# Expert results kept by lower and higher expert, and loaded once the slots that complete them are done

### What is the reference?

```python
x = x + attention(layernorm(x))
xf = layernorm(x)                                  # 4096 tokens of 128
gates = sigmoid(xf @ Wg)
vals, idx = top_k(gates, 2)                        # two experts for each token
vals = vals / vals.sum(axis=-1, keepdims=True)
shared = silu(xf @ Ws1) * (xf @ Ws3) @ Ws2
h = silu(einsum('td,edf->tef', xf, We1)) * einsum('td,edf->tef', xf, We3)
routed = einsum('tef,efd,te->td', h, We2, w)       # w: vals at idx, else 0
x = x + (shared + routed) / 3
```

### Which lines change?

The planes of y_tok no longer hold the best and the second expert's result of a token, but the lower- and the higher-numbered expert's. The routing works out for each token which of its two experts is lower, with four more operations on VectorE or six on GpSimd per batch. During slots 8 to 13 VectorE works out five points, as counts of finished slots: the end of the last expert but one (no lower expert is numbered higher), and for each batch the end of its rows of the last expert. SyncE reads them into registers, waits on the scatters' semaphores against those counts, loads the lower plane behind the first point, and two chunks of the higher plane behind each of the others. VectorE adds all chunks of the lower plane first, then those of the higher, and ScalarE issues the stores. In the last batch, the choice's last step comes before the copy of the counts. The diff, cut to its core:

```diff
+RING_SLOTS = -(-SLOTS // Y_RING) * Y_RING
...
+        then(dve, rt, nc.vector.tensor_tensor(rt.plane[:], rt.picked[:, 0, :], rt.picked[:, 1, :], ALU.is_lt))
+        then(dve, rt, nc.vector.tensor_scalar(rt.plane[:], rt.plane[:], float(B * S), None, ALU.mult))
+        then(dve, rt, nc.vector.tensor_tensor(result_row(rt, b, 0), rt.token_id[:, 0, tiles], rt.plane[:], ALU.add))
+        then(dve, rt, nc.vector.tensor_tensor(result_row(rt, b, 1), rt.token_id[:, 1, tiles], rt.plane[:], ALU.subtract))
+
+
+def result_row(rt, b, k):
+    return rt.token_row[:, TB * b:TB * b + TB, k, D + 1].bitcast(I32)
...
+    pool_then(pool, rt, nc.gpsimd.tensor_tensor(rt.plane[:], rt.picked[:, 1, :], rt.picked[:, 0, :], ALU.subtract))
+    pool_then(pool, rt, nc.gpsimd.tensor_scalar(rt.plane[:], rt.plane[:], 0.0, float(B * S), ALU.is_gt, ALU.mult))
+    pool_then(pool, rt, nc.gpsimd.tensor_tensor(rt.result_f[:, 0, :], rt.token_id[:, 0, tiles], rt.plane[:], ALU.add))
+    pool_then(pool, rt, nc.gpsimd.tensor_tensor(rt.result_f[:, 1, :], rt.token_id[:, 1, tiles], rt.plane[:], ALU.subtract))
+    for k in range(TOP):
+        pool_then(pool, rt, nc.gpsimd.tensor_copy(result_row(rt, b, k), rt.result_f[:, k, :]))
...
-        def load_results(eng, k):
+        def load_results(eng, k, chunks):
             src = rt.y_tok[B * S * k:B * S * k + B * S, :].rearrange("(p t) d -> p t d", t=T)
-            for i in range(Y_RING):
-                eng.wait_ge(y_stored[i], 16 * len(range(i, SLOTS, Y_RING)))
-            for c in range(CHUNKS):
+            for c in chunks:
                 eng.dma_start(routed[:, c, k, :, :], src[:, SC * c:SC * c + SC, :]).then_inc(routed_in[k][c], 16)
...
-            load_results(sp, 0)
-            for c in range(CHUNKS):
-                sp.wait_ge(final_done, c + 1)
-                sp.dma_start(out_tiles[:, SC * c:SC * c + SC, :], x_all[:, SC * c:SC * c + SC, :]).then_inc(stored, 16)
-            sp.wait_ge(stored, 16 * CHUNKS)
+
+            def wait_for_slots(point):
+                counts = nc.values_load_multi_w_load_instructions(
+                    due[0:1, Y_RING * point:Y_RING * point + Y_RING], engines=(mybir.EngineType.SP,), min_val=16, max_val=16 * RING_SLOTS // Y_RING)[1]
+                for i in range(Y_RING):
+                    sp.wait_ge(y_stored[i], counts[i])
+
+            sp.wait_ge(due_done, 1)
+            wait_for_slots(0)
+            load_results(sp, 0, range(CHUNKS))
+            for b in range(B):
+                wait_for_slots(1 + b)
+                load_results(sp, 1, range(2 * b, 2 * b + 2))
+            for i in range(Y_RING):
+                sp.wait_ge(y_stored[i], 16 * len(range(i, SLOTS, Y_RING)))
...
-                    then(dve, rt, nc.vector.tensor_copy(n_expert[:], ps_total))
+                    then(dve, rt, nc.vector.reduce_sum(n_expert[:], ps_total.rearrange("p (b e) -> p e b", b=B), AX))
+                    then(dve, rt, nc.vector.tensor_copy(in_last[:], ps_total.rearrange("p (b e) -> p b e", b=B)[:, :, NE - 1]))
...
+            def find_points(step):
+
+                if step == 0:
+                    then(dve, rt, nc.vector.tensor_tensor(last_before[:], rt.earlier[:, 0:B, 0:B], in_last[:].rearrange("p (a b) -> p a b", a=1).to_broadcast([P, B, B]), ALU.mult))
+                    then(dve, rt, nc.vector.reduce_sum(so_far[:], last_before[:], AX))
+                if step == 1:
+                    then(dve, rt, nc.vector.tensor_tensor(last_over[:], so_far[:].rearrange("p (b a) -> p b a", a=1).to_broadcast([P, B, T]),
+                                                 rt.tile_counts[:].rearrange("p (a t) -> p a t", a=1).to_broadcast([P, B, T]), ALU.is_gt))
+                    then(dve, rt, nc.vector.reduce_sum(last_tiles[:], last_over[:], AX))
+                if step == 2:
+                    then(dve, rt, nc.vector.tensor_copy(points[:, 0:1], end[:, NE - 2:NE - 1]))
+                    then(dve, rt, nc.vector.tensor_tensor(points[:, 1:POINTS], last_tiles[:], end[:, NE - 2:NE - 1].to_broadcast([P, B]), ALU.add))
+                if step == 3:
+                    then(dve, rt, nc.vector.tensor_tensor(passed[:], points[:].rearrange("p (c a) -> p c a", a=1).to_broadcast([P, POINTS, RING_SLOTS]),
+                                                 rt.ring_slots[:].rearrange("p (a s) -> p a s", a=1).to_broadcast([P, POINTS, RING_SLOTS]), ALU.is_gt))
+                if step == 4:
+                    then(dve, rt, nc.vector.reduce_sum(due_f[:], passed[:].rearrange("p c (k i) -> p c i k", i=Y_RING), AX))
+                if step == 5:
+                    nc.vector.tensor_scalar(due[:], due_f[:].rearrange("p c i -> p (c i)"), 16.0, None, ALU.mult).then_inc(due_done, 1)
...
+            choose(nc, dve, rt, B - 1, CHOOSE_STEPS - 1)
             copy_counts(nc, dve, rt, B - 1, ps_counts)
-            choose(nc, dve, rt, B - 1, CHOOSE_STEPS - 1)
...
+                if 8 <= j < 14:
+                    find_points(j - 8)
             for c in range(CHUNKS):
                 tiles = slice(SC * c, SC * c + SC)
                 dve.wait_ge(routed_in[0][c], 16)
                 nc.vector.tensor_tensor(x_all[:, tiles, :], x_all[:, tiles, :], routed[:, c, 0, :, :], ALU.add).then_inc(first_added, 1)
+            for c in range(CHUNKS):
+                tiles = slice(SC * c, SC * c + SC)
                 dve.wait_ge(first_added, c + 1)
                 dve.wait_ge(routed_in[1][c], 16)
                 nc.vector.tensor_tensor(x_all[:, tiles, :], x_all[:, tiles, :], routed[:, c, 1, :, :], ALU.add).then_inc(final_done, 1)
...
-            load_results(act, 1)
+            for c in range(CHUNKS):
+                act.wait_ge(final_done, c + 1)
+                act.dma_start(out_tiles[:, SC * c:SC * c + SC, :], x_all[:, SC * c:SC * c + SC, :]).then_inc(stored, 16)
+            act.wait_ge(stored, 16 * CHUNKS)
...
-                    ins = nc.tensor.matmul(ps_total, rt.counts[:, b, :], first_tile, start=b == 0, stop=b == B - 1)
+                    ins = nc.tensor.matmul(ps_total[:, NE * b:NE * b + NE], rt.counts[:, b, :], first_tile, start=True, stop=True)
```

More of the change, by code:

```diff
@@ L41 @@
 ROW_RING, Y_RING = 12, 6
+RING_SLOTS = -(-SLOTS // Y_RING) * Y_RING
 LOADS, GROUP = 8, 24
 PAD_STEPS = 2
-CONSTS = 15
+CONSTS = 16
+POINTS = B + 1
 MASKED = -1.0e30
@@ L294, in __init__ @@
         self.shared_down = sb("shared_down", [P, 2, D])
-        self.best, self.second, self.total, self.pick = (sb(n, [P, TB]) for n in ("best", "second", "total", "pick"))
+        self.best, self.second, self.total, self.plane = (sb(n, [P, TB]) for n in ("best", "second", "total", "plane"))
+        self.picked, self.result_f = sb("picked", [P, TOP, TB]), sb("result_f", [P, TOP, TB])
+        self.token_id, self.ring_slots = sb("token_id", [P, TOP, T]), sb("ring_slots", [P, RING_SLOTS])
         self.equal, self.rest = (sb(n, [P, TB, NE]) for n in ("equal", "rest"))
@@ L394, in pick @@
         then(dve, rt, nc.vector.tensor_tensor(rt.equal[:], rt.equal[:], over_tiles(rt.descending[:]), ALU.mult))
-        then(dve, rt, nc.vector.reduce_max(rt.pick[:], rt.equal[:], AX))
-        then(dve, rt, nc.vector.tensor_tensor(rt.chosen[:, k, :, :], over_tiles(rt.descending[:]), over_experts(rt.pick[:]), ALU.is_equal))
+        then(dve, rt, nc.vector.reduce_max(rt.picked[:, k, :], rt.equal[:], AX))
+        then(dve, rt, nc.vector.tensor_tensor(rt.chosen[:, k, :, :], over_tiles(rt.descending[:]), over_experts(rt.picked[:, k, :]), ALU.is_equal))
     if step == 0:
@@ L983, in constants @@
                                         pattern=[[1, NE * TB]], channel_multiplier=-1).then_inc(rt.const_step, 1)
-                nc.gpsimd.iota(rt.token_row[:, :, :, D + 1:ROW].bitcast(I32), pattern=[[1, T], [B * S, TOP]], base=0, channel_multiplier=T).then_inc(rt.const_step, 1)
-                for m, pattern, base in ((rt.region_start, [[REGION, NE]], -1), (rt.tile_counts, [[P, T]], 0), (rt.slot_numbers, [[1, SLOTS]], 0)):
+                nc.gpsimd.iota(rt.token_id[:], pattern=[[B * S, TOP], [1, T]], base=0, channel_multiplier=T, allow_small_or_imprecise_dtypes=True).then_inc(rt.const_step, 1)
+                for m, pattern, base in ((rt.region_start, [[REGION, NE]], -1), (rt.tile_counts, [[P, T]], 0), (rt.slot_numbers, [[1, SLOTS]], 0), (rt.ring_slots, [[1, RING_SLOTS]], 0)):
                     nc.gpsimd.iota(m[:], pattern=pattern, base=base, channel_multiplier=0, allow_small_or_imprecise_dtypes=True).then_inc(rt.const_step, 1)
@@ L1332, in feed_forward @@
         pad_at_f = sb("pad_at_f", [P, NE])
+        in_last, so_far, last_before = sb("in_last", [P, B]), sb("so_far", [P, B]), sb("last_before", [P, B, B])
+        last_over, last_tiles, points = sb("last_over", [P, B, T]), sb("last_tiles", [P, B]), sb("points", [P, POINTS])
+        passed, due_f, due = sb("passed", [P, POINTS, RING_SLOTS]), sb("due_f", [P, POINTS, Y_RING]), sb("due", [P, POINTS * Y_RING], I32)
```

(10 more changed lines are left out.)

### What did one profiled run look like?

The page is one execution under the profiler, slowest core; times in us unless marked ns, Lnnn a source line. Parts: engine busy times, 40 slices in busy tenths (PEclk is TensorE's granted clock), DMA queues, the critical chain, the costliest instruction groups (busy, mean ns, idle before and its releaser), DMA issues.

```text
span 719.9 us, 14732 instructions
## 1 busy us (share of the span) xinstructions
PE 641.8 (89%) x4352; PEld 390.9 (54%) x4352; DVE 561.2 (78%) x1865; ACT 448.1 (62%) x998; POOL 318.4 (44%) x444
## 2 busy tenths in 40 slices
PE   3868899999999999999999999999766989999960
PEld 2745544444444545444545444444266978887850
DVE  3667889999999997999897989884555866565645
ACT  4751167888778677777677767778713536565630
POOL 4951522323222362233784133665653716665650
PEclk9985589999999999999999989999977999999985
DMA  5685112122114102213322121311282123332319
GB/s 139 186 253 150 24 30 59 23 56 54 23 43 110 45 22 54 51 43 82 82 58 66 42 50 47 97 32 51 62 259 71 60 49 91 87 92 81 93 57 335
DMA packets 82943, 59.55 MB, mean 83 GB/s; under 512 B 40256, under 2 KB 69696, under 8 KB 82864
## 3 DMA queue, kind: packets, MB, share of 16 engines
q1 hardware_dynamic: 77072, 47.17, 24.5%
q0 software_dynamic: 4320, 8.92, 3.7%
q10 hardware_dynamic: 1472, 2.51, 1.0%
HBM read 32.45 MB, written 23.48 MB: 78 GB/s over the span
## 4 chain that ended last, share of the span: by engine, by line
PE 59%; DVE 15%; issue 5%; DMA 4%; SPq 3%; POOL 2%; ACT 2%; ACTq 0%; POOLq 0%; DVEq 0%
PE ps_out L1242 13%; PE ps_scores L1189 13%; PE ps_max L243 11%; DVE masked L261 6%; PE ps_ffn L1684 4%; DVE row_max L264 3%; PE ps_ffn L1667 2%; PE ps_ffn L1669 2%; PE ps_ffn L1668 2%; PE ps_ffn L1676 2%; PE ps_ffn L1647 2%; DMA spare<-y_tok 1%; POOL x_sorted L356 1%; PE ps_ffn L1655 1%; PE ps_ffn L1635 1%
## 5 line engine op out<-in xcount | busy, mean ns | idle before, releaser
L1060 ACT ACTIVATE probs<-ps_scores 128x512 f32<-128x512 f32 (+2 forms) x640 | 306.6, 563 | 111.3 <-PE ps_scores L1189 110.4
L243 PE MATMUL ps_max<-k_rows,q_diag 64*128 64x512 f32 (+7 forms) x768 | 232.4, 404 | 16.8 <-DMA q_diag<-q_parts 6.1
L1189 PE MATMUL ps_scores<-q_diag,k_rows 64*128 64x512 f32 (+2 forms) x640 | 210.3, 424 | 0.2 <-ACT probs L1060 0.2
L264 DVE TENSOR_REDUCE row_max<-ps_max 128x1 f32<-128x512 f32 x256 | 164.7, 684 | 10.1 <-PE ps_max L243 9.6
L1189 PEld LDWEIGHTS ps_scores<-q_diag,k_rows 64*128 64x128 f32 x640 | 104.0, 191 | 115.6 <-ACT probs L1060 103.1
L1242 PE MATMUL ps_out<-probs,v_one 128*32 128x512 f32 (+3 forms) x1536 | 160.6, 505 | 1.1 <-POOL probs L957 1.1
L243 PEld LDWEIGHTS ps_max<-k_rows,q_diag 64*128 64x128 f32 x768 | 121.0, 197 | 74.4 <-DVE row_max L261 41.7
L957 POOL TENSOR_SCALAR_AFFINE_SELECT probs<-probs 128x512 f32<-128x512 f32 x128 | 81.8, 640 | 165.9 <-ACT probs L1060 165.6
L261 DVE CUSTOM_DVE_ANT_0 masked<-ps_max,mask_bf,row_max 128x512 bf16<-128x512 f32 (+7 forms) x256 | 131.2, 513 | 9.0 <-PE ps_max L243 9.0
L261 DVE CUSTOM_DVE_ANT_0 masked<-ps_max,mask_bf 128x64 bf16<-128x64 f32 (+7 forms) x256 | 114.2, 451 | 10.4 <-PE ps_max L243 10.3
L1419 POOL DMA_INDIRECT y_tok<-y,rows x71 | 68.0, 957 | 55.9 <-DVE y L1502 55.3
(11 more groups left out here) (205 smaller groups left out, 845.0 us busy)
## 6 DMA issues: line engine op xcount, KB each, us to landing
rows<-x_sorted SPq DMA_DIRECT2D x71, 65.0 KB, 1.9
q_diag<-q_parts SPq DMA_DIRECT2D x64, 72.0 KB
k_rows<-k_parts SPq DMA_DIRECT2D x60, 64.0 KB
heads_out<-heads SPq DMA_DIRECT2D x128, 18.0 KB
x_all<-in_L_attn_x SPq DMA_DIRECT2D x4, 512.0 KB
q_parts<-qh SPq DMA_DIRECT2D x8, 256.0 KB, 3.1
k_parts<-kh SPq DMA_DIRECT2D x8, 256.0 KB, 3.2
q_parts<-ql SPq DMA_DIRECT2D x8, 256.0 KB, 3.5
```

Of the source, the lines that this page charges most:

```text
L243: ins = nc.tensor.matmul(mx.ps[:, bank, at:at + n], keep["q_diag"][slot][rows, i, :, :].rearrange("p h r -> p (h r)"), keep["k_rows"][slot ...
L264: ins = nc.vector.reduce_max(best, src, AX)
L1060: nc.scalar.activation(probs[:, c % SLOTS_P, h:h + together, 0:w], ps_scores[:, i % 4, 0:together * w].rearrange("p (h w) -> p h w", h=tog ...
L1189: nc.tensor.matmul(out, k_rows[slot][rows, P * j:P * j + P], moving, start=True, stop=True).then_inc(scores_done, 1)
```

### How long did it take before?

| measure | us |
|---|---|
| median of 3 runs (724.39 to 730.52) | 727.99 |
| span of the profiled execution | 719.9 |
| shared expert and last batch's routing, about | 520 to 586 |
| slots, about | 586 to 697 |
| adds and stores of the result | 699 to 719.9 |
| one slot, from the matmul of L1667 to the next slot's | 1.47 |
| TensorE busy in the whole span | 641.8 (89%) |
| VectorE busy in the whole span | 561.2 (78%) |

### Did it help?

The edit saved 0.69% of the run time.

The changed kernel took 721.14 us (median of 20 runs, 715.59 to 726.89), beside 725.97 us for the kernel before (20 runs, 720.32 to 734.5). The ratio is 0.9931, with a 95% interval from 0.9911 to 0.9951: faster by 0.7%, or some 5 us.

What follows compares the result with a forecast made beforehand. Transfers were taken to bound the kernel's end. An end 8 to 8.5 us earlier, less 0.5 us in the slots and perhaps 0.5 in attention, was put at net 7.5 us: 720.5 us, between 716.5 and 725.5.

Steps and rivals of the forecast that it cites:

- The main cause: At the kernel's end, transfers bound the time; the change takes 4.2 MB of loads out of this tail.
- The end's size: From VectorE's last slot result at 696.35 us, adds and stores bring the end to 711.5 to 712: 8 to 8.5 gained.
- The lower plane was there in time: Lower plane's loads begin some 15 us before the end and land before the adds.
- 16 adds run back to back: On VectorE after the last slot, 16 adds spaced 0.61 to 0.7 us take 10.4 us, to about 706.8.
- the stores: Stores start behind the ninth add, keep up roughly with the adds, and take 4.5 to 5.3 us again.
- The slots: Six pieces of up to 0.7 us beside the slots slip little on TensorE: 0.5 us in all.
- The four operations added to the last batch's routing: They fit into VectorE's 2.48 us of idle time ahead of the counts.
- The way to the other side: Early loads delay scatters beyond six results; last eleven slots take 2.3 us, not 1.47; 729 us; over 1% slower: 0.03.
- The sum: Whole kernel: net 7.5 us gained, time 720.5 us; chance of faster by over 1% 0.52, within 1% 0.45.
- A cost of the operations added in attention: Added small operations on GpSimd and VectorE during attention may cost 0.5 us.

### Why was the prediction right, and where its steps missed?

**The main cause: right.** The prediction said that transfers bound the end, and that moving 4.2 MB of loads under the slots frees it. From the last scatter's issue to the end of the span the kernel took 22.7 us before and 14.9 after. With all loads held back until the last scatter had landed, and the rest of the change in place, it was 23.5 us again; that kernel took 729.3 us beside 727.19 for the kernel before (23 runs made beside the experiments). So the gain hangs on the early issue.

**The end's size: right in sum, wrong in its parts.** From VectorE's last copy to the end, 15.2 to 15.7 us were forecast and 15.8 measured (701.40 to 717.2). The lower plane was there in time: its loads began 10.9 us before the last copy ended. (The forecast said some 15 us, though its own eight slots at 1.47 us are 11.8.) The step that failed is that 16 adds run back to back, in 10.4 us: they took 12.4. The last two waited 2.5 us, as the higher plane's last loads were issued 5.8 us behind the last scatter. SyncE needs some 2.5 us to read six counts into registers for each point, and the points come one behind the other; the forecast gave this nothing. With constants in place of the registers the wait was gone and the adds took 9.7 us. The last loads were still issued 3.0 us behind the last scatter, when they waited for slower scatters to land.

That the sum fits all the same is luck, and lies in its second part, the stores. They were forecast to end 4.5 to 5.3 us behind the last add. It was 3.5 us with the adds held up, as ScalarE had nearly caught up with its issues. It was 5.6 us with constants in place of the registers, when the last add came 2.7 us earlier and the end only 0.6 us, and 3.2 us when only two of the eight stores were left. Adds and stores finish close together, so shortening one alone gains little.

**The slots: the arithmetic rightly sized, a second cost missed.** The forecast was 0.5 us for the arithmetic in slots 8 to 13. The slots took 1.0 us more, of which leaving the arithmetic out gave back 0.46; three slots of 1.60 to 1.65 us carry it. The other half is a slower pace in every slot, by less than 0.01 us each. It stands in all six kernels that carry the changed routing, also without the arithmetic, and stays unexplained. The four operations added to the last batch's routing did fit into VectorE's idle time, as forecast: from the last store of heads to the first result's scatter it took 69.5 us, with 69.6 before.

**The way to the other side: its mechanism was there, its harm was not.** Early loads do delay the scatters: their median landing went from 2.2 to 4.7 us, and was 2.6 us with the loads held back. But six results may be on their way, 8.8 us at 1.47 us a slot, and the slots kept 1.48 us beside the loads; the feared 2.3 us a slot never came. The delay reached only the loads that wait for those scatters.

**The sum: too large, and the hit on the time is partly luck.** Forecast were 7.5 us less, the top of the 7 to 7.5 that its terms add up to. By the stages of the two profiled executions it is 6.8 (7.8 at the end less 1.0 in the slots). The runs gave 4.8 us, by the interval 3.6 to 6.5. The time itself, 721.14, came within 0.6 us of the 720.5 forecast because the forecast started from the median of three runs, 727.99, and 20 runs of the same kernel gave 725.97: a start 2.0 us too high made up for most of the gain that was missing.

What takes the 2 us between the stages and the runs is open. A cost of the operations added in attention, to which the forecast gave 0.5 us, could hold it: with the changed routing alone, and the loads, adds and stores of the kernel before, the ratio was 1.0016 (0.9988 to 1.0044), which allows nothing as well as 3 us. Against it speaks the kernel with constants in place of the registers, which carries the same operations: its runs gained 8.0 us (6.2 to 12.4 by the ratio's interval), and its stages give 7.4. One and the same attention code took between 418.8 and 425.5 us from one execution to the next, so single profiles cannot settle it.

### What carries over to other kernels?

Where a last stage loads what an earlier one stored, ask which part of the earlier stage each load really needs; an order of the rows that completes some of them early lets the loads run under it. If the points are known only at run time, price the reading of them too. Reading them ahead of the first load, instead of between the loads, would take it off that path; no run here tried this, and with the reading taken out altogether the end got shorter by only 0.6 us (14.9 to 14.3 behind the last scatter's issue). So see what stands next in line: when adds and stores end together, taking a wait out of one shows only in the other.

### What did the runs show that was not expected?

- Reading one point's six counts into SyncE's registers, with a check of each and the waits behind it, takes about 2.5 us (705.63 to 708.10), six to eight times what issuing one load of 256 KB takes (0.32 to 0.43 us).
- A scatter's landing rose from 2.2 to 4.7 us beside loads that keep the transfer engines 80% busy or more in most of that time, and to 5.2 us in the kernel with constants. The Trainium skill's page "DMA: Bandwidth & Descriptors", section "Queues, rings and completion order", states that each transfer engine takes turns between the queues that have work for it, a packet at a time; the trace agrees so far as the scatter, on a queue of its own, was slowed and not shut out.
- A clock of 0.59 against 0.67 from 40 to 110 us, in code that both kernels share, went with 4.0 us at the first store of heads: most of what the change is worth. From 50 to 100 us the later one stood at 0.50, the lower level of 1.2 GHz, throughout; the other had 0.77 from 50 to 60 us and 0.68 from 90 to 100, partly at 2.4 GHz. In the 10 us ahead, TensorE was busy for 6.83 and 7.01 us. In the five other traces the clock was 0.66 or 0.67 and the first store came at 101.7 to 103.3 us, beside 106.0 and 102.0 in these two. Stage against stage told more here than span against span.
